# Byte offsets for the query loads, and the edge one-hots of the attention passes on ScalarE, in a stack of four graph layers

## The diff under test

Three things are done. The window of query rows is addressed as bytes: the table of window starts is multiplied once by the row's size (4 values of 4 bytes in pass 0, 132 values of 4 bytes later), and each load takes the byte offset from it. The edge-by-node one-hot of the attention passes is made on ScalarE, by four squares of (node minus edge's node), one for each tile, and one Relu of one minus that over the group; VectorE no longer makes it there. In pass 0 the messages of a group are four products with a scalar for each partition, in place of one product of two tensors. TensorE waits for the messages by their own semaphore.

```diff
             def attention_inputs(a):
                 b, k = att_base(a), a["k"]
+                row = 4 * a["ww"]
+                win = a["win"].rearrange("n w -> (n w)").bitcast(u8)
+                sp.wait_ge(S["offsets_ready"], 1 if k == 0 else 2)
...
-                    bases = load_values(sp, baseI[0:1, TPG * s:TPG * s + TPG], f"base_{k}_{s}", TPG, N)
+                    bases = load_values(sp, baseI[0:1, TPG * s:TPG * s + TPG], f"base_{k}_{s}", TPG, 4 * a["ww"] * N)
...
-                        sp.dma_start(qwin[:, s % QS, t, 0:a["ww"]], a["win"][ds(bases[t], P), :]).then_inc(qwin_in[s % QS], 16)
+                        sp.dma_start(qwin[:, s % QS, t, 0:a["ww"]].bitcast(u8),
+                                     win[ds(bases[t], P * row)].rearrange("(p w) -> p w", w=row)).then_inc(qwin_in[s % QS], 16)

+            def edge_onehots(to, s):      # ScalarE
+                for t in range(TPG):
+                    last = act.activation(to[:, t, :], iota_j[:], ACT.Square, bias=dstP[:, TPG * s + t:TPG * s + t + 1], scale=-1.0)
+                own.step(last)
+                act.wait_ge(own.sem, own.value())
+                act.activation(to, to, ACT.Relu, bias=1.0, scale=-1.0).then_inc(S["s_ready"], 1)
...
-                for s in range(NG + 3):
+                for s in range(NG + LAG - 2):
                     if s < NG:
                         edge_terms(s)
+                    u = s + 2 - LAG
+                    if 0 <= u < NG:
+                        if u >= SBN:
+                            act.wait_ge(S["ex_ready"], b + u - SBN + 1)
+                        edge_onehots(Sb[:, u % SBN], u)
                     if s + TS < NG:
                         targets(s + TS)

                 def messages(s):          # VectorE
...
-                    tt(msg[:, s % 2].rearrange("p t (h d) -> p t h d", h=H), v, f, ALU.mult).then_inc(S["msg_ready"], 1)
-                    tt(Sb[:, s % SBN], iota_j[:].unsqueeze(1).broadcast_to([P, TPG, P]),
-                       dstP[:, TPG * s:TPG * s + TPG].unsqueeze(2).broadcast_to([P, TPG, P]),
-                       ALU.is_equal).then_inc(S["s_ready"], 1)
+                    if L3:
+                        last = tt(msg[:, s % 2].rearrange("p t (h d) -> p t h d", h=H), v, f, ALU.mult)
+                    else:
+                        for t in range(TPG):
+                            last = dve.tensor_scalar(msg[:, s % 2, t, :], v[:, t, 0, :],
+                                                     pe8[:, s // GPC % 2, 0, TPG * g + t:TPG * g + t + 1], None, ALU.mult)
+                    last.then_inc(S["msg_ready"], 1)

                 def node_sums(s):         # TensorE
...
+                    pe.wait_ge(S["msg_ready"], b + s + 1)
                     pe.wait_ge(S["s_ready"], sb0 + s + 1)
```

More of the change, by code:

```diff
@@ L32, in gnn_stack_kernel @@
 def gnn_stack_kernel(nc, A, out):
-    f32, bf16, i32, u32 = mybir.dt.float32, mybir.dt.bfloat16, mybir.dt.int32, mybir.dt.uint32
+    f32, bf16, i32, u32, u8 = mybir.dt.float32, mybir.dt.bfloat16, mybir.dt.int32, mybir.dt.uint32, mybir.dt.uint8
     ALU, ACT, AX = mybir.AluOpType, mybir.ActivationFunctionType, mybir.AxisListType
@@ L203, in gnn_stack_kernel @@
                            for a, n in ((0, 6), (6, 2), (8, 8)))
+        offsets_f = msg[0:1, 0].rearrange("p t d -> p (t d)")[:, 0:T]
         tmpA = msg[:, 1, :, :]
@@ L232, in gnn_stack_kernel @@
         names = """query_pads_stored tstored0 tstored1 tstored2 tstored3 tstored4 staged_odd part_ready ext_zeroed edge_ready
-            spans_ready consts_ready edges_zeroed edges_loaded dst_copied pads_stored dst_loaded x_zeroed x_loaded
+            spans_ready offsets_ready offsets_read consts_ready edges_zeroed edges_loaded dst_copied pads_stored dst_loaded x_zeroed x_loaded
             weights_in1  lanes_ready lanesT_ready  drow_stored pen_stored pen_loaded idx_ready
@@ L743, in _ @@
             then(dve.tensor_copy(tile_f, baseI[:]))
+            then(dve.tensor_scalar(baseI[:], tile_f, 4.0 * ATT[0]["ww"], None, ALU.mult))
+            dve.memset(done_mark[:], 0.0).then_inc(S["offsets_ready"], 1)
             tf = tile_f.rearrange("q (g t) -> q g t", t=TPG)
@@ L1058, in _ @@
             extras()
+            dve.tensor_copy(offsets_f, baseI[:]).then_inc(S["offsets_read"], 1)
+            dve.wait_ge(S["offsets_read"], 1)
+            dve.tensor_scalar(baseI[:], offsets_f, float(ATT[1]["ww"] // ATT[0]["ww"]), None, ALU.mult).then_inc(S["offsets_ready"], 1)
             dve.tensor_copy(sel_deg, ident[0:8, 2:3].broadcast_to([8, P])).then_inc(S["deg_ready"], 1)
```

## What the kernel has to compute

```python
# GAT (pass 0)
wx_src = h @ W1.T;  wx_tgt = h @ W2.T
s_i = wx_tgt @ a_s;  s_j = wx_src @ a_t
e = leaky_relu(s_i[tgt] + s_j[src], 0.2)
ex = exp(e - segment_max(e, tgt)[tgt])
alpha = ex / segment_sum(ex, tgt)[tgt]
out = segment_sum(wx_src[src] * alpha[:, None], tgt)

# transformer convolution (passes 1 and 2; H = 4 heads of C = 32)
q, k, v = x @ Wq + bq, x @ Wk + bk, x @ Wv + bv
kj, vj = k[src] + ea @ We, v[src] + ea @ We
alpha = einsum('ehc,ehc->eh', q[dst], kj) / sqrt(C)
p = exp(alpha - segment_max(alpha, dst)[dst])
out = segment_sum(vj * (p / segment_sum(p, dst)[dst]), dst) + x @ Ws + bs
```

## The kernel as it stood

| | |
|---|---|
| time, median of 3 runs | 4495.89 us (4486.61 to 4515.4) |
| time of the profiled execution | 4503.79 us |
| span of the profiled execution | 4502.0 us |
| busy in the span | PE 2240.5 us (50%), DVE 1858.4 us (41%), ACT 589.6 us (13%), POOL 2647.3 us (59%) |
| granted TensorE clock, mean | 0.706 of full speed |
| instructions | 44077 |

### One profiled run, no edit

The page is one execution under the profiler, slowest core; times in us unless marked ns, Lnnn a source line. Parts: engine busy times, 40 slices in busy tenths (PEclk is TensorE's granted clock), DMA queues, the critical chain, the costliest instruction groups (busy, mean ns, idle before and its releaser), DMA issues.

```text
span 4502.0 us, 44077 instructions
## 1 busy us (share of the span) xinstructions
PE 2240.5 (50%) x12460; PEld 1759.0 (39%) x12460; DVE 1858.4 (41%) x3953; ACT 589.6 (13%) x1289; POOL 2647.3 (59%) x2561
## 2 busy tenths in 40 slices
PE   2157676873233352333332333426666682666657
PEld 1145555632222242322322232225555552555545
DVE  4024444742222231222221222316666681666658
ACT  1122222130000020000000000212222211222220
POOL 0656666126666636767466666256776635677763
PEclk9987777885556565555555555657787895788778
DMA  3323233131111111111111111144554524454551
GB/s 69 68 53 64 61 65 63 20 129 47 46 47 46 46 40 44 47 46 48 39 53 48 47 45 47 53 130 135 142 143 136 146 67 135 140 148 138 146 138 43
DMA packets 345055, 356.71 MB, mean 79 GB/s; under 512 B 125614, under 2 KB 267637, under 8 KB 344821
## 3 DMA queue, kind: packets, MB, share of 16 engines
q0 software_dynamic: 93184, 219.12, 18.1%
q1 hardware_dynamic: 245494, 132.86, 11.4%
q10 hardware_dynamic: 6148, 1.93, 0.2%
HBM read 323.81 MB, written 30.05 MB: 79 GB/s over the span
## 4 chain that ended last, share of the span: by engine, by line
another core or an unknown queue 30%; PE 28%; issue 14%; DVE 13%; POOL 8%; SPq 4%; DMA 1%; ACT 1%; DVEq 0%; ACTq 0%; POOLq 0%
PE NU L1142 11%; PE QX L1142 9%; POOL gathered_rows L469 7%; PE MTB L1142 6%; DVE sums_transposed L706 3%; SPq L397 3%; DVE messages L706 1%; DVE extra_sums_transposed L706 1%; DVE edge_node_onehot L706 1%; DVE query_key_products L706 1%; PE MID L1142 1%; DVE scan_scores L883 1%; SPq L341 0%; DMA open_tiles<-end_ahead_penalty 0%
## 5 line engine op out<-in xcount | busy, mean ns | idle before, releaser
L455 POOL DMA_INDIRECT gathered_rows<-key_value_rows,src_index x832 | 935.8, 1125 | 529.2 <-issue 254.2
L469 POOL DMA_INDIRECT gathered_rows<-gcn_rows,src_index x832 | 805.5, 968 | 462.6 <-issue 249.4
L706 DVE TENSOR_TENSOR sums_transposed<-sums_transposed,NU 128x512 f32 x624 | 425.1, 681 | 1514.2 <-remote 1173.2
L1142 PE MATMUL NU<-start_penalty,zero_weights 128*128 128x512 bf16 x624 | 299.7, 480 | 1147.3 <-DVE sums_transposed L706 830.0
L455 POOL DMA_INDIRECT gathered_rows<-gat_rows,src_index x416 | 444.1, 1068 | 359.8 <-issue 125.3
L1142 PEld LDWEIGHTS NU<-start_penalty,zero_weights 128*128 128x128 bf16 x624 | 78.0, 125 | 1207.9 <-DVE sums_transposed L706 868.1
L469 POOL DMA_INDIRECT gathered_rows<-relation_rows,src_relation_index x416 | 402.0, 966 | 208.0 <-issue 122.1
L1142 PE MATMUL NU<-gathered_rows 128*128 128x128 f32 x2496 | 485.4, 359 | 51.6 <-DMA gathered_rows<-gcn_rows,src_index 40.0
L1142 PEld LDWEIGHTS NU<-gathered_rows 128*128 128x128 f32 x2496 | 479.3, 271 | 75.9 <-issue 53.5
L1142 PEld LDWEIGHTS NU<-edge_node_onehot,messages 128*128 128x128 f32 x2496 | 393.7, 224 | 24.9 <-issue 6.4
L1142 PE MATMUL NU<-edge_node_onehot,messages 128*128 128x128 f32 x2496 | 392.0, 308 | 6.1 <-issue 5.8
(11 more groups left out here) (250 smaller groups left out, 2272.5 us busy)
## 6 DMA issues: line engine op xcount, KB each, us to landing
query_window<-query_rows SPq DMA_DIRECT2D x832, 66.0 KB
dst_in_window_row<-dst_in_window SPq DMA_DIRECT2D x156, 256.0 KB
gathered_rows<-gcn_rows,src_index POOLq DMA_INDIRECT x832
gathered_rows<-key_value_rows,src_index POOLq DMA_INDIRECT x832
relation_rows<-gathered_rows SPq DMA_DIRECT2D x25, 512.0 KB, 2.6
gathered_rows<-gat_rows,src_index POOLq DMA_INDIRECT x416
query_window<-gat_target_scores SPq DMA_DIRECT2D x416, 2.0 KB
gathered_rows<-relation_rows,src_relation_index POOLq DMA_INDIRECT x416
```

Of the source, the lines that this page charges most:

```text
L455: pool.indirect_dma_start(out=rows_of(a, s)[:, t, :], out_offset=None, in_=a["table"], in_offset=bass.IndirectOffsetOnAxis(ap=srcI[:, TPG ...
L469: pool.indirect_dma_start(out=lrows[:, TPG * (K % LRING) + t, :], out_offset=None, in_=p["table"], in_offset=bass.IndirectOffsetOnAxis(ap= ...
L706: return dve.tensor_tensor(o, x, y, op)
L1142: return pe.matmul(o, l, r, start=start, stop=stop)
```

## Expected

The prediction saw no engine full in the attention passes; pass 1's chain was about 41% TensorE and 29% unexplained waits. Gains of 40 and 30 us minus 20 gave 50 us less: 4445 us, 4350 to 4550 in 8 of 10 cases.

## Timing with the edit

New time over old: 1.0131, so slower.

| | before | after |
|---|---|---|
| time, median of 10 runs | 4505.3 us | 4565.58 us (4539.28 to 4576.66) |
| ratio to before, 95% interval | | 1.0131 (1.0107 to 1.0156) |
| span of the profiled execution | 4502.0 us | 4551.2 us |
| PE busy | 2240.5 us | 2320.7 us |
| DVE busy | 1858.4 us | 1696.9 us |

The change makes the kernel 1.3% slower, some 60 us, though VectorE is busy 161 us less and GpSimd 183 us less. All three attention passes lose, each a little: from its first query load to its last, pass 0 took 712.0 us before and 724.2 after; from pass 1's first load to pass 2's last it was 1470.4 and 1505.1 us. The stretch between, with the linear passes, stayed the same (2087.9 and 2086.4 us).

What follows compares the result with a forecast made beforehand.

Steps and rivals of the forecast that it cites:

- 40 us of gain: Attention passes: dropping VectorE's one-hot saves its chain share, 1.9% of some 2100 us, about 40 us.
- 20 us of cost: Exponentials stand behind ScalarE's added work, so VectorE waits about 0.5 us in each of 39 chunks, 20 us back.
- The 30 us of the loads: Query loads lose each address's multiplication; a sixth of SyncE's issuing, 4% of the chain or 180 us, was put at 30 us.
- ScalarE's load: Five more activations, 2 us together, take ScalarE from about 1.5 to 3.5 us in a group of some 6.5 us.
- VectorE's wait for the exponentials: VectorE waits for a chunk's exponentials behind ScalarE's new work: about 0.5 us in each of 39 chunks.
- strongest way to the other side: ScalarE waits for an earlier group's sums; its 2 us enter each chunk's maxima chain three times: 39 times 3 us, about 4610 us.
- nothing counted for the scalar products: Pass 0's messages: one product replaced by four of a quarter the size, counted as no change in time.
- the unexplained holes: Long waits without a record, 29% of pass 1's chain, one 16.30 us; nothing in the change removes them for certain.

## Review

### Why the prediction was wrong

The forecast was 4445 us, 50 us less; measured were 60 us more.

**The main cause is the move of the edge one-hots from VectorE to ScalarE.** Alone it made the kernel 1.98% slower (ratio 1.0157 to 1.0239), 87 us, where the forecast counted 40 us of gain and 20 us of cost for it; the byte offsets alone gave 0.29% and the scalar products of pass 0 nothing (0.9999). VectorE's time was not what the steps waited for: in the changed kernel it is busy 161 us less (1858.4 to 1696.9 us) and idles 284 us more ahead of its additions to the sums (1514.2 to 1798.3 us). Which part of the change costs is shown by this; why it costs so much is shown only in part, as said below.

**The step that failed is the gain of 40 us for VectorE's one-hot, taken as its share of the chain of waits, 1.9% of some 2100 us.** An operation's share of the chain of waits was taken for what its removal is worth. With the one-hot left out altogether and none put elsewhere, the kernel did not gain 40 us; it lost 22 (1.0056, 1.0039 to 1.0072). The chain names who was last at each step of one execution. It does not say who would be last without him; here a third of the chain is waits that no record explains, and those may stand close behind.

**The 30 us of the loads were mis-sized, in the right direction.** The byte offsets alone gave 13 us (0.9971 of 4542, between 3 and 23 us). The register operation that they save took 37 ns in the median, 1248 times. SyncE's share of the chain fell from 4% to 1%, and 13 of the 30 us came out as time.

**ScalarE's load was sized well and its effect wrong.** 2 us for a group were estimated; the four squares and the Relu took 397.9 + 196.5 us for 312 groups, 1.9 us. VectorE's wait for the exponentials came to 2.2 us a chunk in passes 1 and 2 (56.1 us against 3.4), where 0.5 was estimated. But neither explains the price: with the one-hots put last in ScalarE's step that wait fell to 12.0 us and the kernel stayed 1.5% slower than before; and with ScalarE also making one-hots in passes 1 and 2 that nobody read, the wait was 43.0 us and the time 1.0005 of before. So the "strongest way to the other side", which had ScalarE's 2 us run into every chunk, named the right engine and a mechanism that these runs speak against in passes 1 and 2; for pass 0 none of them tried it.

**TensorE had no term in the forecast, and lost time.** It has the same matmuls, and in the three attention passes it is busy 93 us longer with them (1385.5 to 1478.9 us); more of them begin while the granted clock is recorded at the lower of its two levels (1.2 GHz): 2083 of 8658 before, 2843 after. This goes along with the loss: by that count, 24 to 26% of the recorded matmuls began at the lower level in the kernels that lost nothing, 27 and 29% in the two that lost half a per cent, 32 to 36% in those that lost 1.3 to 2.2%. Whether the slower matmuls make the loss, or TensorE only stops more often because the others are late, no run separates.

**What was right:** nothing counted for the scalar products, and the unexplained holes stayed.

**How the 1.98% divides is settled in part.** Leaving VectorE's one-hot out of all three passes costs 0.56%. Letting TensorE take ScalarE's one-hots in passes 1 and 2, VectorE still making its own, costs 0.50% (0.25 to 0.75). That leaves about 0.9% which no run isolated; parts measured on different chips need not add up exactly. The traces point to pass 0 for much of it. From its first query load to its last addition of extra sums it took 735 to 765 us in the six kernels that do not make its edge one-hots on ScalarE, and 776 to 803 us in the five that do; on one chip it was 755 us with the byte offsets alone and with the scalar products alone, and 791 us with the one-hots moved alone. The means differ by 35 us, 0.8% of the kernel, from one execution of each.

Why pass 0 loses is open. ScalarE's group of squares there (changed kernel, 130 to 920 us):

```profile
L573 ACT ACTIVATE edge_node_onehot<-iota_window,dst_in_window_by_edge 128x128 f32<-128x128 f32 x416 | 132.5, 389 | 268.2 <-remote 181.1 <-PE MTB L1168 70.3 <-issue 8.4
L631 ACT ACTIVATE window_distance<-dst_in_window_row,minus_partition 128x512 bf16<-128x512 bf16 x104 | 73.5, 707 | 125.4 <-remote 69.4 <-issue 42.6 <-DMA dst_in_window_row<-dst_in_window 8.5
```

ScalarE stands 268.2 us ahead of the squares, 70.3 us of it recorded as a wait for TensorE's sums of an earlier group, which free a one-hot slot, and 181.1 us unexplained; the window one-hots of the coming expansions stand behind it. In passes 1 and 2 it stands 5 us there. But before the change ScalarE stood 469.1 us ahead of the window one-hots of this pass, so it does not wait longer than it did, and that the order of its queue is pass 0's loss is argued and was not tried. Why TensorE loses by taking ScalarE's one-hots, when ScalarE's work itself is free in passes 1 and 2, stays open too.

**Why VectorE's one-hot was even of use** is shown half-way. Gathers beside it were longer in passes 1 and 2: 1125 ns before, 994 without any one-hot, 1091 ns with it put back for nobody into the changed kernel, 957 with an equally long operation in its place that reads PSUM. Shorter gathers gave GpSimd only longer stops (683.2 against 529.2 us), since it waits for the ring. Whether the pace of the gathers is what costs the 0.56% is not settled: the last two kernels, which differ in it, took 1.0163 and 1.0216 of the time before, in the expected order but with intervals that meet. The Trainium skill, "SBUF — State Buffer", section "SBUF: two separate sides", says that VectorE and GpSimd share a pair of ports as an exclusive lock, which an operation of VectorE with two inputs from SBUF takes against a GpSimd operation that reads SBUF. The trace agrees in direction, with 1091 against 957 ns.

### What to carry to other kernels

A share in the chain of waits is not a saving: before work is moved off an engine, take it away altogether in one run, and if the time does not fall, there is nothing to move it for. A new wait of the right size is only a suspect until a run removes it; here VectorE waited 56 us for ScalarE in a kernel that lost, and 43 us in one that lost nothing. Work that is moved to another engine brings its waits along: look in that engine's queue at what now stands behind them, and try whether it costs. And look at the engine that was given nothing new: TensorE's time for the same matmuls rose with the loss.

### What the runs showed of the hardware

VectorE's waits without an explanation are for TensorE, whose records end earlier than its semaphores tell. In the three attention passes of the kernel before they come to 738 us, and each ended with a semaphore that TensorE's matmuls raise. One of them, in the timeline of pass 1 (start, us, engine, line, operation): the matmul that VectorE's next operation waited for is recorded as done by 3178.05 us; its semaphore came at 3192.66, and the operation, which waited for nothing else, began at 3192.69, 14.64 us after the recorded end:

```profile
3177.69 0.36 PE L1142 MATMUL MID<-ones_row,max_after_tile 1*128 1x1 f32 x2
...
3192.69 0.36 DVE L951 SCALAR_TENSOR_TENSOR segment_max<-start_seen_penalty,MID,forward_max 128x128 f32<-128x128 bf16 x1 [16.30 <-remote]
```

The Trainium skill, "Perfetto Trace Analysis", section "Tensor Engine Instruction (MATMUL, LD_WEIGHTS)", says that the end of a matmul in a profile is estimated and not observed; this agrees with the row, and it does not say what held TensorE up, which no run here shows either.

SyncE's issuing varies as much: in the kernel before, a register operation ahead of a query load took 37 ns in the median and up to 1399, and eight query loads, whose median is 333 ns each, took 12.77 us in the stop just shown and 7.76 us in one of 10.91 us of the changed kernel. In the stop shown GpSimd went on: ten gathers start between 3177.52 and 3188.81 us, one every 1.25 us.
